# Attention maxima held as four rows of Q against one-hot rows of K, with two shifts in the order of the work

**Profiler page.** One profiled execution on the slowest core, in us unless ns is written; L12 is line 12 of the kernel. 1 busy time (PEld: TensorE's weight loads), 2 busy tenths in 40 slices (PEclk: granted clock), 3 DMA queues, 4 the chain that ended last, 5 costly groups with the idle time before them and its releaser, 6 DMA issues.

```text
span 511.6 us, 11752 instructions
## 1 busy us (share of the span) xinstructions
PE 488.4 (95%) x4350; PEld 457.2 (89%) x4350; DVE 357.6 (70%) x767; ACT 267.5 (52%) x584; POOL 282.6 (55%) x339
## 2 busy tenths in 40 slices
PE   8879999999899999999889999999999999999996
PEld 6658989989899999898779999899999999999994
DVE  6857777867577878887668769866486555855444
ACT  4476766656576666667676532444335343243331
POOL 6564566656366666551775446744376344854440
PEclk9999999999899999999999999999999999999999
DMA  7785786787757777554701000010000100001001
GB/s 214 187 264 139 190 214 147 168 177 182 169 135 172 174 170 162 118 120 100 205 15 18 0 1 1 1 33 1 1 0 2 33 1 1 0 2 33 0 1 32
DMA packets 51144, 45.83 MB, mean 90 GB/s; under 512 B 33935, under 2 KB 40115, under 8 KB 51088
## 3 DMA queue, kind: packets, MB, share of 16 engines
q1 hardware_dynamic: 41310, 23.18, 19.6%
q0 software_dynamic: 7504, 18.69, 14.6%
q10 hardware_dynamic: 2274, 3.21, 1.9%
HBM read 20.59 MB, written 6.66 MB: 53 GB/s over the span
## 4 chain that ended last, share of the span: by engine, by line
PE 80%; DVE 8%; DMA 6%; issue 2%; ACT 2%; SPq 1%; DVEq 0%; ACTq 0%
PE bank L1360 13%; PE bank L1221 7%; PE bank L1364 7%; PE bank L1377 6%; PE bank L1412 6%; PE bank L1238 6%; PE bank L1203 6%; PE bank L1251 5%; DMA QS<-crow 5%; PE bank L1191 4%; PE bank L1392 4%; PE bank L1284 2%; PE bank L1178 2%; PE bank L1395 2%; DVE nmax L969 2%
## 5 line engine op out<-in xcount | busy, mean ns | idle before, releaser
L969 DVE TENSOR_REDUCE nmax<-bank 100x1 f32<-100x361 f32 x256 | 130.4, 529 | 44.5 <-PE bank L1221 38.7
L419 POOL TENSOR_TENSOR awl<-hb,awh 128x400 fp32r<-128x400 f32 x63 | 70.1, 1114 | 109.3 <-ACT awh L627 109.3
L529 ACT ACTIVATE pt<-bank 120x400 f32<-120x400 f32 (+1 forms) x192 | 90.5, 502 | 29.8 <-PE bank L1238 15.8
L627 ACT ACTIVATE awh<-hb 128x400 fp32r<-128x400 f32 x64 | 34.5, 539 | 119.4 <-DVE hb L905 119.1
L1221 PE MATMUL bank<-KS,QS 96*100 96x362 f32 x256 | 87.5, 360 | 4.7 <-DVE nmax L969 4.5
L898 DVE TENSOR_TENSOR hb<-sil,bank 128x400 f32<-128x400 f32 x64 | 36.5, 570 | 72.4 <-PE bank L1377 38.0
L1238 PE MATMUL bank<-QS,KS 97*120 97x200 f32 (+1 forms) x384 | 67.7, 274 | 4.8 <-DMA QS<-crow 3.7
L1238 PEld LDWEIGHTS bank<-QS,KS 97*120 97x120 f32 (+1 forms) x384 | 59.7, 186 | 7.3 <-DMA QS<-crow 4.8
L328 POOL TENSOR_TENSOR cth<-craw,cth 128x724 fp32r<-128x724 f32 x16 | 27.7, 1730 | 65.8 <-ACT cth L475 60.4
L1221 PEld LDWEIGHTS bank<-KS,QS 96*100 96x100 f32 x256 | 41.8, 167 | 13.4 <-DVE nmax L969 6.9
L333 POOL DMA_DIRECT2D QS<-q_dram x90 | 46.0, 519 | 0.4 <-issue 0.2
(11 more groups left out here) (220 smaller groups left out, 1112.2 us busy)
## 6 DMA issues: line engine op xcount, KB each, us to landing
KS<-kn SPq DMA_DIRECT2D x128, 90.5 KB, 2.8
KS<-kn POOLq DMA_DIRECT2D x64, 90.5 KB, 3.5
craw<-ctxT POOLq DMA_DIRECT2D x14, 361.0 KB, 5.6
QS<-q_dram POOLq DMA_DIRECT2D x92, 50.0 KB, 4.0
q_dram<-qn ACTq DMA_DIRECT2D x4, 400.0 KB, 3.8
o_dram<-on SPq DMA_DIRECT2D x16, 100.0 KB
xr<-o_dram SPq DMA_DIRECT2D x16, 100.0 KB
y<-xs SPq DMA_DIRECT2D x8, 200.0 KB
```

Source lines behind the costliest of these rows:

```text
L419: nc.gpsimd.tensor_tensor(awl[:, g % 2, slot], hb[:, slot], awh[:, g % 2, slot].bitcast(F32), ALU.subtract).then_inc(m["p_awl"], 1)
L529: nc.scalar.activation(pt[0:TW[t], u, :], pT[u % 3][0:TW[t], 0:CS], ACT.Exp, scale=float(DH) ** -0.5).then_inc(m["act_e"], 1)
L969: nc.vector.tensor_reduce(nmax[:, pos:pos + 1], pS[h % 2][0:S, 0:T], AX.X, ALU.max, negate=True).then_inc(m["dve_s"], 1)
```

**Starting point.**

| what | value |
|---|---|
| time, median of 3 | 511.59 us (511.42 to 512.55) |
| profiled execution: its own time, its span | 513.5 us, 511.6 us |
| TensorE matmul busy | 488.4 us, 95% of the span |
| VectorE, ScalarE, GpSimd busy | 70%, 52%, 55% |
| chain that ended last, by engine | TensorE 80%, VectorE 8%, DMA 6%, ScalarE 2% |
| DMA QS<-crow on that chain | 5% |
| copy into crow, mean of 32 | 0.24 us |
| TensorE's wait for QS<-crow in the last attention step | 0.98 us |
| fill of K's row of ones, once at the start | 2.47 us |

**Computes.**

```python
x = x + tanh(g_xattn[0]) * xattn(layernorm(x), ctx, ctx, ...)
# xattn: Q = q @ Wq.T + bq ; K = k @ Wk.T + bk ; V = v @ Wv.T + bv   (16 heads)
dot = einsum('bhsd,bhtd->bhst', Q, K) / sqrt(16)
scores = softmax(dot, axis=-1)
out = einsum('bhst,bhtd->bhsd', scores, V) @ Wh.T + bh
# then, per token t, over 8 experts e with low-rank pairs (a, b):
x = x + tanh(g_ffn[0]) * ffn(layernorm(x), ...)   # silu(h1) * h3, top two experts weighted
```

**Patch.** The maxima of eight heads are transposed in two groups of four (even and odd heads), and four partitions (96 to 99) of Q hold them, each beside the heads of a group; four partitions of K hold one-hot rows that pick the right one. ScalarE copies straight from PSUM into QS, one copy of 4x400 for each group of four heads, four for a sequence, and crow with its DMA is gone. In a step the two copies of the next sequence stand behind expo 7 and ahead of v_out(b, 1). The output turn (on_turn) moves from before s_head 11 to behind units 9 and 10. In last_step weights_of_two moves behind first_sum. K's one-hot rows are made by four copies out of the identity in place of a fill.

```diff
+MR = 2 * KT
...
-        KS[1] = sba("KS1", [97, 4, KT, TP], F32R)
-        QS[1] = sba("QS1", [97, 4, 2, KT, S], F32R)
+        KS[1] = sba("KS1", [96 + MR, 4, KT, TP], F32R)
+        QS[1] = sba("QS1", [96 + MR, 4, 2, KT, S], F32R)
...
-            def row_copy(b, half):
-                act.wait_ge(m["pe_cT"], 2 * b + half + 1)
-                wait(act, ("cr_a", "cr_b")[half], 16 * b)
-                nc.scalar.activation(crow[:, half, :], row_bank(b, half)[0:H // 2, 0:S], ACT.Copy).then_inc(m["act_c"], 1)
-
-            def row_send(b, half):
-                act.wait_ge(m["act_c"], 2 * b + half + 1)
-                act.dma_start(QS[b % 3][96:97, 2 * half:2 * half + 2, :, :, :].rearrange("o a b c d -> o (a b c d)").bitcast(F32),
-                              crow[:, half, :].bitcast(F32)).then_inc(m[("cr_a", "cr_b")[half]], 16)
+            def row_out(b, g):
+                act.wait_ge(m["pe_cT"], 2 * b + g // 2 + 1)
+                if b < 3:
+                    act.wait_ge(m["zero"], b + 1)
+                rows = row_bank(b, g // 2)[0:MR, 0:2 * S].rearrange("p (o h s) -> p o h s", o=2, h=1)
+                nc.scalar.activation(QS[b % 3][96:96 + MR, g], spread(rows, 2, KT), ACT.Copy).then_inc(m["act_c"], 1)
...
-                row_out(i, 1)
+                row_out(i, 2)
+                row_out(i, 3)
                 expo(i, 0)
...
                 expo(i, 6)
-                row_copy(i + 1, 0)
                 expo(i, 7)
+                row_out(i + 1, 0)
+                row_out(i + 1, 1)
                 if has_k(i):
                     v_out(b, 1)
...
                 expo(i, 9)
-                row_send(i + 1, 0)
...
-            nc.vector.memset(KS[0][96:97].bitcast(F32), 1.0).then_inc(m["ones"], 1)
+            dve.wait_ge(m["ident_ok"], 2)
+            for g in range(4):
+                nc.vector.tensor_copy(KS[0][96:96 + MR, g],
+                                      spread(ident[96:96 + MR, 96 + g % 2 * KT:96 + g % 2 * KT + KT].rearrange("p (j o) -> p j o", o=1), 2, TP)).then_inc(m["ones"], 1)
...
-                pos = h // 4 * 4 + h % 2 * 2 + h % 4 // 2
+                pos = h // 8 * 8 + h % 2 * MR + h % 8 // 2
...
                 turned_o(i)
-                weights_of_two(0)
                 first_u(0, 0)
                 first_u(0, 1)
                 first_sum(i)
+                weights_of_two(0)
...
             def row_turn(b, half):
                 wait(pe, "dve_s", H * b + 8 * half + 8)
-                nc.tensor.transpose(row_bank(b, half)[0:H // 2, 0:S], nmax[:, 8 * half:8 * half + 8],
-                                    ident[0:S, 0:S]).then_inc(m["pe_cT"], 1)
+                for odd in range(2):
+                    at = 8 * half + MR * odd
+                    last = nc.tensor.transpose(row_bank(b, half)[0:MR, odd * S:(odd + 1) * S], nmax[:, at:at + MR], ident[0:S, 0:S])
+                last.then_inc(m["pe_cT"], 1)
...
-                if u == 0:
-                    wait(pe, "cr_a", 16 * (b + 1))
-                if u == UN // 2:
-                    wait(pe, "cr_b", 16 * (b + 1))
+                if t == 0:
+                    pe.wait_ge(m["act_c"], 4 * b + q + 1)
...
             def on_turn(i):
                 if has_s(i):
-                    wait(pe, "act_c", 2 * i + 3)
+                    pe.wait_ge(m["act_c"], 4 * i + 6)
...
-                if has_y(i):
-                    on_turn(i)
                 s_head(i + 1, 11)
                 if i == B - 2:
                     token_turn(0, 1)
                 st_unit(i, 9)
                 st_unit(i, 10)
+                if has_y(i):
+                    on_turn(i)
                 s_head(i + 1, 12)
```

More of the change, by code:

```diff
@@ L109, in program @@
         KS, QS = [None] * 3, [None] * 3
-        KS[1] = sba("KS1", [97, 4, KT, TP], F32R)
-        QS[1] = sba("QS1", [97, 4, 2, KT, S], F32R)
+        KS[1] = sba("KS1", [96 + MR, 4, KT, TP], F32R)
+        QS[1] = sba("QS1", [96 + MR, 4, 2, KT, S], F32R)
         kn = sba("kn", [128, 2, 2, KT, TP], F32R)
         for n in (2, 0):
-            KS[n] = sba(f"KS{n}", [97, 4, KT, TP], F32R)
-            QS[n] = sba(f"QS{n}", [97, 4, 2, KT, S], F32R)
+            KS[n] = sba(f"KS{n}", [96 + MR, 4, KT, TP], F32R)
+            QS[n] = sba(f"QS{n}", [96 + MR, 4, 2, KT, S], F32R)
         va = sba("va", [121, 3, NT, H, VW])
@@ L123, in program @@
         nmax = sba("nmax", [S, H])
-        crow = sba("crow", [H // 2, 2, S], F32R)
         osb = sba("osb", [128, NQ, S])
@@ L182, in program @@
                        (a2[:, fs], a2h[:, fs], a2l[:, fs]), (w2[:, fs], w2h[:, fs], w2l[:, fs])]
-        names = ("wq_in wk_in wv_in w_in sm_in cr_a cr_b exp_ok xo xi zero craw_ok ident_ok st0 st1 st2 st3 rstd_ok nmr_ok xb_ok xn_ok xn1_ok xnT_t xnT_ok ones va_ok "
+        names = ("wq_in wk_in wv_in w_in sm_in exp_ok xo xi zero craw_ok ident_ok st0 st1 st2 st3 rstd_ok nmr_ok xb_ok xn_ok xn1_ok xnT_t xnT_ok ones va_ok "
                  "q_mm q_h q_l tg_ok bh_ok tbh_ok wkv_h wkv_l ctx_ha ctx_h ctx_l pe_k act_kh dve_kl pe_v act_v "
@@ L236, in _ @@
             x_load(3)
-            sp.wait_ge(m["ones"], 1)
+            sp.wait_ge(m["ones"], 4)
             for n in range(1, 3):
-                sp.dma_start(KS[n][96:97].rearrange("o g j t -> o (g j t)").bitcast(F32),
-                             KS[0][96:97].rearrange("o g j t -> o (g j t)").bitcast(F32)).then_inc(ones_in, 16)
+                sp.dma_start(KS[n][96:96 + MR].rearrange("o g j t -> o (g j t)").bitcast(F32),
+                             KS[0][96:96 + MR].rearrange("o g j t -> o (g j t)").bitcast(F32)).then_inc(ones_in, 16)
             def k_stack(b, g):
@@ L508, in v_out @@
                                      ACT.Copy).then_inc(m["act_v"], 1)
-            def row_out(b, half):
-                row_copy(b, half)
-                row_send(b, half)
-            def row_copy(b, half):
-                act.wait_ge(m["pe_cT"], 2 * b + half + 1)
-                wait(act, ("cr_a", "cr_b")[half], 16 * b)
-                nc.scalar.activation(crow[:, half, :], row_bank(b, half)[0:H // 2, 0:S], ACT.Copy).then_inc(m["act_c"], 1)
-            def row_send(b, half):
-                act.wait_ge(m["act_c"], 2 * b + half + 1)
-                act.dma_start(QS[b % 3][96:97, 2 * half:2 * half + 2, :, :, :].rearrange("o a b c d -> o (a b c d)").bitcast(F32),
-                              crow[:, half, :].bitcast(F32)).then_inc(m[("cr_a", "cr_b")[half]], 16)
+            def row_out(b, g):
[4 more added lines that the diff above has]
+                nc.scalar.activation(QS[b % 3][96:96 + MR, g], spread(rows, 2, KT), ACT.Copy).then_inc(m["act_c"], 1)
             def expo(b, u):
@@ L574, in _ @@
             row_out(0, 0)
+            row_out(0, 1)
             q_high(2, 1)
@@ L1258, in o_turn @@
                 else:
-                    wait(pe, "act_c", min(2 * i + 1, 2 * B))
+                    wait(pe, "act_c", min(4 * i + 2, 4 * B))
                     wait(pe, "dve_x1", i - 2)
@@ L1292, in token_turn @@
                     if j == 0:
-                        pe.wait_ge(m["act_c"], 2 * (B - 1))
+                        pe.wait_ge(m["act_c"], 4 * (B - 1))
                     else:
@@ L1323, in u_proj @@
                     elif a:
-                        pe.wait_ge(m["act_c"], 2 * B)
+                        pe.wait_ge(m["act_c"], 4 * B)
                     for t, (hw, hc) in enumerate(TERMS):
@@ L1500, in _ @@
             s_head(0, 11)
-            pe.wait_ge(m["act_c"], 1)
+            pe.wait_ge(m["act_c"], 2)
             v_proj(1, 1)
@@ L1520, in body @@
                 wait(pe, "act_v", min(NT * (i + 2), NT * B))
-                wait(pe, "act_c", 2 * i)
+                wait(pe, "act_c", 4 * i)
                 row_turn(i, 1)
@@ L1527, in body @@
                         pe.wait_ge(m["tbh_ok"], 1)
-                    pe.wait_ge(m["act_c"], 2 * i + 1)
+                    pe.wait_ge(m["act_c"], 4 * i + 2)
                     wait(pe, "dve_x1", i - 2)
@@ L1537, in body @@
                 if has_k(i):
-                    pe.wait_ge(m["act_c"], 2 * i + 2)
+                    pe.wait_ge(m["act_c"], 4 * i + 4)
                     k_part(b, 1, 0, 3)
@@ L1597, in last_step @@
                 pe.wait_ge(m["act_v"], NT * B)
-                pe.wait_ge(m["act_c"], 2 * i)
+                pe.wait_ge(m["act_c"], 4 * i)
                 row_turn(i, 1)
```

**Outcome.** Slower: a run takes 0.6% more time than it did.

| | before | changed |
|---|---|---|
| median of 28 runs each | 512.44 us | 515.74 us |
| ratio, 95% interval | | 1.006 (1.0045 to 1.0074) |
| profiled execution: its own time, span | 513.5 us, 511.6 us | 516.1 us, 514.3 us |
| first 96 output matmuls start | 52.85 us | 60.82 us |
| from there to the fifteenth such group | 194.5 us | 190.3 us |

The three last rows add up: 8.0 us lost at the start, 4.2 and 1.1 us gained behind it, 2.7 us more in all. The 96 output matmuls of a step (2.20 us on the chain) are good markers, as they stand once in each step in both kernels.

What follows compares the result with a forecast made beforehand. The prediction took TensorE, with matmuls back to back, as the bound in the sixteen attention steps. From 511.6 us it took 6.3 us of gains and added 2.8 and 1.4 us: 509.5 us, between 507.0 and 512.5 us.

Steps and rivals of the forecast that it cites:

- the start: At the kernel's start, a 2.47 us fill is traded for four copies, within half a microsecond either way.
- waits for the transfer of the maxima: TensorE's waits in four places for maxima moved from ScalarE's row into Q: 2.7 of 3.7 us counted as gain.
- the masked operands: The first bias matmul's 0.8 us wait for masked operands should end by putting those operands first.
- wait for the output reload: One TensorE wait of 1.1 us for the output turn's reload, to be absorbed by moving that turn two units later.
- wait of 1.9 us: TensorE's longest wait for the transfer of the maxima, part of the 3.7 us in four places.
- 1.7 us of clock: Loss in two 3 us stretches at granted clocks 0.70 and 0.73 after TensorE's longest transfer wait, counted as gain.
- second transpose: One more transpose in each of 32 turns, 0.09 us on the chain each, adding 2.8 us.
- copies of four rows: ScalarE's four copies a step, about 0.49 us each, replacing two small copies and two issues.
- late V copy: Second V copy about 0.7 us later; TensorE's third V part may wait 0.1 us in 14 steps: 1.4 us.
- strongest way to a slower kernel: Late V copy or output turn behind both copies holds TensorE 0.4 us in each of 14 steps: 5.6 us, giving 513.7 us.

**Why the prediction was wrong: the start, priced at half a microsecond, cost eight.**

The forecast was 509.5 us (507.0 to 512.5) from 511.6 us, a gain of 2.1 us. The changed kernel took 515.74 us against 512.44 us, 0.6% slower.

**The step that failed** was the sentence that the start "trades a 2.47 us fill for four copies, within half a microsecond either way". That was an operation count with no look at what GpSimd did beside them. The four VectorE copies of the one-hot rows took 5.83 us, since GpSimd was filling the Q tiles at the same time: two copies beside the fills took 3.18 and 1.84 us, two after them 0.52 us each. With GpSimd's fills held back until the copies were done, all four took 1.88 us.

The Trainium skill, page "SBUF — State Buffer", section "SBUF: two separate sides", calls the port pair that VectorE and GpSimd share an exclusive lock: of a VectorE operation in a two-port mode and a GpSimd operation, the one that starts first has it for its whole instruction. The trace agrees that the copy, which began 0.01 us after the first GpSimd fill, was shut out; but it lost more than one instruction, as it ended only after the second fill. The old VectorE fill took 2.47 us beside the same GpSimd fills, for one partition as for four, and those kept their 1.43 us each; no run shows it without them.

**The main cause of the measured outcome** is this start: the four copies, held up by GpSimd's fills, and the fall of TensorE's clock behind them. The copies made VectorE's statistics 3.07 us late; TensorE stood still for 4.2 us, its granted clock was 0.50, 1.2 GHz in place of 2.4 GHz, from 12 to 18 us and again near 36 us, and its first output matmuls came 8.0 us late. With 27 more unused transposes of the identity at the start, so that TensorE did not stand still, the clock stayed at 1.00, the first output came 4.7 us earlier and the time was 512.61 us, 3.1 us less. The kernel before with nothing but the four copies added took 517.68 us, 5.2 us more.

The Trainium skill, page "TensorE: Matmul & The Clock Gate", section "What's actually happening", says that the clock is halved by default and that activity releases it; the run with more transposes agrees in so far as the clock stayed at 1.00 while TensorE was kept at work.

**A second step was missing altogether**: the ones of K are handed on to two more tiles by transfers ahead of the first store of Q, and the change makes each 45.2 KB in place of 11.3 KB. The forecast named no price for it. With only that in the kernel before, the store landed some 2.8 us later and the kernel took 3.4 us more. In the changed kernel it hides behind the slow copies: the store is issued only at 19.4 us there, and its reload follows after 3.3 us. That is why putting the old fill back alone gained only 2.3 us (513.42 us): the second delay took the first one's place. What holds the store behind the larger transfer was not tried.

**What the forecast had right, and what it had from one execution only.** With the old fill, and the larger transfers moved behind the first stores of Q, the changed kernel took 509.73 us against 512.87 us, ratio 0.9931 (0.9905 to 0.9957). The fill leaves out that the right maximum is picked, but it keeps all the work of the attention steps. So the rest of the change gained 3.1 us by the medians and 2.3 us by the fastest executions (508.4 and 510.7 us), where the forecast had 2.1 us for everything. Its terms did not all come out:

- The waits for the transfer of the maxima and for the masked operands went, as forecast; a wait of 0.5 us for other low-rank operands came in the last attention step, and those for exponentials near it grew from 1.0 to 1.4 us.
- The wait for the output reload went in the changed kernel's profiled execution, but not for good: with the old fill put back alone TensorE waited 1.2 us for it, and with the transfers moved as well 0.4 us. That the moved output turn absorbs it is not shown.
- The wait of 1.9 us and the 1.7 us of clock behind it were events of the one execution that was read. Two other executions of the old order had transfer waits of 3.4 and 2.1 us in all, the longest 1.2 us, and no fall of the clock behind them.
- From the first to the fifteenth output group the changed order needed 190.3 us, the order before 194.5 us; I had forecast 1.6 us less there (5.5 us of waits and clock, less 2.5 us and 1.4 us of new work). The 4.2 us are in part luck: the two other executions of the old order needed 191.5 and 191.7 us, and two of the changed order 191.7 and 191.3 us.
- The second transpose costs what was said: 0.17 us on the chain for both, against 0.09 us for one. (32 of them are 2.9 us, the sum had 2.8 us.)
- The copies of four rows took 0.48 us each. The 1.4 us for TensorE waiting on the late V copy did not come: undisturbed steps take 13.5 us with the change and 13.3 us before, and two more transposes of 0.09 us account for that. The strongest way to a slower kernel that the forecast named, these same late copies, did not happen; the kernel became slower another way.
- From the fifteenth output group to the end 1.1 us were gained, 0.8 us forecast.

**What to carry to other kernels.**

A change that touches how a constant is made is priced in the stretch where it is made: ask what GpSimd is doing beside VectorE in the same microseconds, and compare the timelines of both engines, not the operation alone. A delay ahead of TensorE can be paid twice when TensorE has run out of work: once as the wait and once as the clock (3.3 us and 4.7 us of the 8.0 us here), so cheap unused matmuls until the real work arrives are worth keeping in step with it. A wait or a fall of the clock that one execution shows is not yet a cost of every execution: read a second one before pricing it. When undoing a suspected cause returns only part of the loss, look for a second delay beside it before calling the suspect innocent.

**What the runs showed of the hardware that was not expected.**

- One VectorE copy of 1x724 elements took 4.55 us: it began as GpSimd's first fill of three did and got through only after all three, 0.52 us alone. It was held up over several GpSimd operations, not over one.
- The small arithmetic is hit as well: a VectorE tensor_scalar on 100x4 elements took 1.46 and 1.28 us beside a GpSimd fill, 0.17 us without.
- A transfer of four partitions (45.2 KB) within SBUF, issued 4 us ahead of a 100 KB store on the same queue, moved that store's landing by some 2.8 us against one of a single partition (11.3 KB). With the transfers moved behind the store, the reload followed 3.4 us after the store's issue, as it had after 3.5 us with the small ones ahead.
- A standstill of TensorE of 2.1 us, behind its first transposes, was followed by 3 us at a granted clock of 0.50; one of 1.7 us at the same place, in another run, was not.
